# Two alternating PSUM banks for row group 2 of the products, and a new order of pooling, in a recommender kernel on one core

**Trace summary.** One profiled execution on the slowest core, in us unless ns is written; L12 is line 12 of the kernel. 1 busy time (PEld: TensorE's weight loads), 2 busy tenths in 40 slices (PEclk: granted clock), 3 DMA queues, 4 the chain that ended last, 5 costly groups with the idle time before them and its releaser, 6 DMA issues.

```text
span 273.0 us, 18351 instructions
## 1 busy us (share of the span) xinstructions
PE 258.4 (95%) x7492; PEld 127.4 (47%) x7492; DVE 208.0 (76%) x1176; ACT 223.2 (82%) x658; POOL 146.7 (54%) x285
## 2 busy tenths in 40 slices
PE   8997999999999999999999999999999999999980
PEld 2324544444454544555445554454544445445540
DVE  0892567877778777787777877778777787777886
ACT  2998878888898888988889888898888988889850
POOL 1300664565555755557555575555665556655562
PEclk9999999999999999999999999999999999999996
DMA  5872766767776777776787777777777776776100
GB/s 200 254 289 62 224 208 186 226 210 232 223 214 213 215 227 228 217 208 204 229 232 214 216 206 226 224 223 214 202 221 233 217 208 206 231 235 209 39 1 10
DMA packets 38195, 54.84 MB, mean 201 GB/s; under 512 B 4240, under 2 KB 37904, under 8 KB 38032
## 3 DMA queue, kind: packets, MB, share of 16 engines
q1 hardware_dynamic: 37872, 54.15, 66.3%
q10 hardware_dynamic: 288, 0.32, 0.3%
HBM read 54.19 MB, written 0.26 MB: 199 GB/s over the span
## 4 chain that ended last, share of the span: by engine, by line
PE 89%; ACT 3%; DVE 3%; DMA 2%; issue 2%; DVEq 0%
PE z_ps L342 27%; PE w_ps L387 25%; PE x_ps L363 18%; PE w_ps L426 6%; PE x_ps L426 6%; ACT act L502 3%; PE z_ps L295 3%; DVE goods L556 2%; DMA act<-w_outer 2%; PE s_ps L342 1%; PE s_ps L295 1%; PE x_ps L295 1%; PE x_ps L308 1%; PE w_ps L295 0%; PE s_ps L426 0%
## 5 line engine op out<-in xcount | busy, mean ns | idle before, releaser
L502 ACT ACTIVATE act<-z_ps,bias 128x200 f32<-128x200 f32 x448 | 149.4, 439 | 34.2 <-PE z_ps L342 17.7
L342 PE MATMUL z_ps<-goods,wm_ring 32*32 32x200 f32 x3584 | 79.6, 339 | 5.7 <-ACT act L502 1.9
L556 DVE CUSTOM_DVE_ANT_0 goods<-w_ps,goods 128x200 f32<-128x200 f32 x122 | 39.8, 364 | 45.2 <-PE s_ps L426 45.2
L263 POOL TENSOR_TENSOR rest<-whole,top 128x200 f32<-128x200 f32 x64 | 36.1, 565 | 66.7 <-DVE top L546 36.7
L556 DVE CUSTOM_DVE_ANT_0 goods<-s_ps,goods 128x200 f32<-128x200 f32 x186 | 60.1, 361 | 0.0
L363 PE MATMUL x_ps<-goods,wx 128*32 128x200 f32 x1024 | 56.7, 338 | 0.2
L387 PE MATMUL w_ps<-act,consts 128*32 128x200 f32 x1024 | 56.6, 339 | 0.3 <-ACT actx L508 0.3
L265 POOL TENSOR_SCALAR mid<-rest,consts 128x200 bf16<-128x200 f32 x64 | 50.1, 783 | 6.3
L342 PEld LDWEIGHTS z_ps<-goods,wm_ring 32*32 32x32 f32 x3584 | 32.1, 103 | 39.3 <-issue 38.6
L241 POOL COPY wx<-wxd 32x96 f32<-32x96 f32 (+1 forms) x88 | 22.9, 260 | 42.3 <-PE x_ps L363 28.1
L556 DVE DVE_READ_ACCUMULATOR2_ANT out_stage<- 128x1 f32 x512 | 42.5, 83 | 0.0
(11 more groups left out here) (45 smaller groups left out, 225.5 us busy)
## 6 DMA issues: line engine op xcount, KB each, us to landing
goods<-goods_t SPq DMA_DIRECT2D x256, 200.0 KB, 2.8
act<-cand_r SPq DMA_DIRECT2D x1, 1024.0 KB, 5.3
act<-cand_u SPq DMA_DIRECT2D x1, 256.0 KB, 2.7
out_t<-out_stage SPq DMA_DIRECT2D x4, 64.0 KB, 2.6
consts<-small ACTq DMA_DIRECT2D x1, 164.5 KB, 5.3
act<-w_outer ACTq DMA_DIRECT2D x1, 144.0 KB, 5.5
pick_sb<-pick SPq DMA_DIRECT2D x1, 128.0 KB, 2.6
```

The costliest lines, as they stand in the source:

```text
L263: nc.gpsimd.tensor_tensor(rest[:, :], whole[:, q % 2, :], top[:, q % 2, :], ALU.subtract).then_inc(part_step, 1)
L342: last = nc.tensor.matmul(z_bank(slot, r)[32 * c:32 * c + 32, N * s:N * s + N], wm_ring[32 * r:32 * r + 32, slot % RING, 4 * s + c, :], go ...
L502: last = nc.scalar.activation(act[:, p % A_SLOTS, r, N * s:N * s + N], z_bank(p, r)[:, N * s:N * s + N], ACT.Sigmoid, bias=bias[:, r, p, s ...
L556: last = nc.vector.tensor_tensor_reduce(goods[:, q % G_SLOTS, v, :], s_banks(q, f)[s][:, N * i:N * i + N], goods[:, q % G_SLOTS, v, :], 1. ...
```

**Timings so far.**

| what | value |
|---|---|
| time, median of 3 | 274.6 us |
| profiled execution: its time, its span | 274.75 us, 273.0 us |
| TensorE busy | 258.4 us, 95% |
| ScalarE busy | 223.2 us, 82% |
| VectorE busy | 208.0 us, 76% |
| GpSimd busy | 146.7 us, 54% |
| TensorE in the chain that ended last | 89% |
| window 120 to 170 us: TensorE busy, granted clock, DMA share | 49.24 of 50 us, 1.00, 0.74 |
| first `products` matmul (s = 0) of two successive pairs | 255.37 and 259.15 us |
| in that pair: spread starts, second half of `products` starts | 255.94 and 256.21 us |
| second spread starts, `row_sums` starts | 256.77 and 257.04 us |

**Task.**

```python
Bs, Ns, Ks = goods.shape                     # 2048, 200, 32 (float32)
outer = jnp.einsum('bi,bnj->bnij', candidate_ad, goods).reshape(Bs, Ns, Ks * Ks)
k_b = jnp.broadcast_to(candidate_ad[:, None, :], (Bs, Ns, Ks))
h1 = jnp.concatenate((k_b, goods, outer), axis=-1)      # 32 * 34 features
act = jax.nn.sigmoid(h1 @ W1 + b1)                       # 36 hidden values
weight = act @ W2 + b2                                   # one weight for each of the 200 rows
out = jnp.sum(goods * weight, axis=1)                    # (2048, 32)
```

**Modification.** Row group 2 of the products, which always wrote bank 2 of `z_ps`, now takes turns by parity of the pair between that bank and `s_ps[0]`; row group 3 takes turns between bank 3 and `s_ps[1]`. In each spread half the second bank is the one of these that the pair before used; the first is `w_ps` or `x_ps`. ScalarE gives `z_read` after row group 1 in place of 2, and a new `z2_read` after row group 2. The wait for the pooling of the spread banks moves from the start of `products` to its row group 2. VectorE pools the two `x_ps` units as the 4th and 5th of the eight; they were the 5th and 6th.

```diff
@@ -104,17 +104,18 @@
         def z_bank(p, r):
-            return z_ps[:, r, :] if r < 3 else (z_ps[:, 3, :], s_ps[0][:, :])[p % 2]
+            return z_ps[:, r, :] if r < 2 or p % 2 == 0 else s_ps[r - 2][:, :]
         def s_banks(q, f):
             if q + LAG >= PAIRS:
                 z0, z1, z2, z3 = (z_ps[:, r, :] for r in range(4))
-                return (((z0, z1), (z2, z3)), ((s_ps[1], x_ps), (z0, z1)), ((z2, z3), (s_ps[1], x_ps)))[q + LAG - PAIRS][f]
-            return ((w_ps, s_ps[1]), (x_ps, z_bank(q + LAG - 1, 3)))[f]
+                return (((z0, z1), (z2, z3)), ((s_ps[0], s_ps[1]), (z0, z1)), ((z2, z3), (s_ps[0], s_ps[1])))[q + LAG - PAIRS][f]
+            return ((w_ps, x_ps)[f], z_bank(q + LAG - 1, 2 + f))
         STEPS = [T_MAIN] + list(range(T_MAIN))
@@ -157,6 +158,7 @@
         z_done = sem("z_done")
         x_done = sem("x_done")
         z_read = sem("z_read")
+        z2_read = sem("z2_read")
         actx_done = sem("actx_done")
         w_done = sem("w_done")
         w_kept = sem("w_kept")
@@ -202,7 +204,7 @@
                 if j == 2:
                     sp.wait_ge(z_done, 4 * i + 4)
                 if j == 3:
-                    sp.wait_ge(z_read, i + 1)
+                    sp.wait_ge(z2_read, i + 1)
             for p in range(PAIRS):
                 for j, v in enumerate(POOLED_ORDER):
@@ -334,10 +336,12 @@
                         pe.wait_ge(z_read, p)
-                    if slot >= LAG + 1:
+                for r in range(4):
+                    if s == 0 and r == 2 and slot >= LAG + 1:
+                        pe.wait_ge(pick_loaded, 16)
+                        pe.wait_ge(pooled[0][1], p)
                         pe.wait_ge(pooled[1][1], p)
-                for r in range(4):
                     for c in range(4):
                         last = nc.tensor.matmul(z_bank(slot, r)[32 * c:32 * c + 32, N * s:N * s + N],
                                                 wm_ring[32 * r:32 * r + 32, slot % RING, 4 * s + c, :],
@@ -396,15 +400,11 @@
                     if slot < PAIRS:
                         pe.wait_ge(w_kept, p)
-                    if 1 <= q and slot < PAIRS:
-                        pe.wait_ge(pooled[0][1], p)
+                        pe.wait_ge(z2_read, p)
                     if slot == PAIRS:
                         pe.wait_ge(z_read, p)
-                    if slot == PAIRS + 1:
-                        pe.wait_ge(pooled[0][1], p - 1)
                     if slot == PAIRS + 2:
                         pe.wait_ge(pooled[1][0], p - 2)
@@ -502,8 +503,10 @@
                         last = nc.scalar.activation(act[:, p % A_SLOTS, r, N * s:N * s + N],
                                                     z_bank(p, r)[:, N * s:N * s + N], ACT.Sigmoid,
                                                     bias=bias[:, r, p, s:s + 1])
+                    if r == 1:
+                        last.then_inc(z_read, 1)
                     if r == 2:
-                        last.then_inc(z_read, 1)
+                        last.then_inc(z2_read, 1)
                 sc.wait_ge(x_done, p + 1)
                 nc.scalar.activation(actx[:, p % A_SLOTS, :], x_ps[:, 0:N], ACT.Sigmoid,
                                      bias=biasx[:, p:p + 1]).then_inc(actx_done, 1)
@@ -545,26 +548,36 @@
                 dve.wait_ge(w_kept, KEPT_FROM + p + 1)
                 nc.vector.tensor_scalar(top[:, p % 2, :], whole[:, p % 2, :], m1, None, ALU.mult).then_inc(top_made, 1)
-            def pool_units(q, f, amid=None):
-                dve.wait_ge(s_done, 2 * q + f + 1)
-                for s in range(2):
-                    if s == 1 and amid is not None:
-                        keep(amid)
-                    for i in range(2):
-                        v = 4 * s + 2 * f + i
-                        u = PAIR_U * q + v
-                        last = nc.vector.tensor_tensor_reduce(
-                            goods[:, q % G_SLOTS, v, :], s_banks(q, f)[s][:, N * i:N * i + N], goods[:, q % G_SLOTS, v, :],
-                            1.0, 0.0, ALU.mult, ALU.add, out_stage[:, u:u + 1])
-                    last.then_inc(pooled[f][s], POOLED_FROM[f][s] + 1 if q == 0 else 1)
+            def pool_unit(q, f, s, i):
+                v = 4 * s + 2 * f + i
+                u = PAIR_U * q + v
+                one = nc.vector.tensor_tensor_reduce(
+                    goods[:, q % G_SLOTS, v, :], s_banks(q, f)[s][:, N * i:N * i + N], goods[:, q % G_SLOTS, v, :],
+                    1.0, 0.0, ALU.mult, ALU.add, out_stage[:, u:u + 1])
+                if i == 1:
+                    one.then_inc(pooled[f][s], POOLED_FROM[f][s] + 1 if q == 0 else 1)
             for p in range(PAIRS + LAG):
                 q = p - LAG
                 if q >= 0:
-                    pool_units(q, 0)
-                    pool_units(q, 1, PAIRS - 1 if p == PAIRS else None)
+                    dve.wait_ge(s_done, 2 * q + 1)
+                    pool_unit(q, 0, 0, 0)
+                    pool_unit(q, 0, 0, 1)
+                    pool_unit(q, 0, 1, 0)
+                    if p >= PAIRS:
+                        pool_unit(q, 0, 1, 1)
+                    dve.wait_ge(s_done, 2 * q + 2)
+                    pool_unit(q, 1, 0, 0)
+                    pool_unit(q, 1, 0, 1)
+                    if p < PAIRS:
+                        pool_unit(q, 0, 1, 1)
+                    if p == PAIRS:
+                        keep(PAIRS - 1)
+                    pool_unit(q, 1, 1, 0)
+                    pool_unit(q, 1, 1, 1)
                 if 1 <= p < PAIRS:
                     keep(p - 1)
```

**Effect.** The kernel now needs 4.5% less time.

| what | before | after |
|---|---|---|
| time, median (four executions each) | 274.94 us | 262.56 us (261.7 to 263.38) |
| ratio to before, 95% interval | | 0.9548 (0.9508 to 0.9587) |
| span of the profiled execution | 273.0 us | 260.5 us |
| period of a pair, median | 3.78 us | 3.57 us |

What follows compares the result with a forecast made beforehand. The prediction took a closed TensorE-ScalarE loop, plus a hold at `x_ps`, to bound the kernel; 0.14 + 0.09 - 0.04 = 0.19 us over some 60 pairs is 11 us, taken as 10.6 us: 264.0 us, range 259.0 to 272.5 us.

Steps and rivals of the forecast that it cites:

- closed loop between TensorE and ScalarE: Products wait for ScalarE's `z_read`: 0.67 + 2.02 + 0.25 + 0.84 = 3.78 us, the whole period; earlier release gives 0.14 us back.
- the x bank: Hold at `x_ps`: x matmuls start 0.06 us after the sixth pooled unit; cost put at 0.09 us a pair.
- time from x to products: TensorE's step from x matmuls to products: 0.96 us, expected at 0.82 us as in the last pair, giving 0.14 us back.
- the rival: The 0.25 us behind `z_read` is TensorE's own change from 128-row to 32-row tiles; mid-product waits stall: 278 us; slower 0.10.
- waits in the middle of the products: Two more waits inside the products cost TensorE's sequencer perhaps 0.04 us.
- nothing else closed first: No other limit before 3.55 us: ScalarE's own work about 3.3 us a pair, the spread-pooling-keeping loop about 3.2 us.

**Why the prediction was right.**

The forecast was 264.0 us in a range of 259.0 to 272.5 us; measured were 262.56 us.

**The main cause: a closed loop between TensorE and ScalarE, opened by the earlier release of the product banks.** Before, TensorE could begin the next pair's products only when ScalarE had read row group 2. From the start of the second half of the products to the first activation went 0.67 us, six activations took 2.02 us, the next products started 0.25 us later, and the first half and a spread took 0.84 us, together 3.78 us, the whole period. Such a sum of steps around a loop always gives the period, so it proves nothing by itself; what pointed to a hold was that only 0.25 us lay between the sixth activation and the products. In the pair of the changed kernel shown above, 0.61 us lie between the end of the activation that is needed (the fourth) and the products. Giving row group 2 alternating banks lets the next pair start when only groups 0 and 1 have been read. The proof is one wait: with the changed kernel's products made to wait for row group 2 again, and all else kept, it took 275.57 us against 275.05 us before the change (ratio 1.0009, interval 0.9992 to 1.0026), with a period of 3.80 us.

**The second cause: the x bank.** The prediction took it that the x matmuls were held by VectorE, which pooled the two units in the x bank as the 5th and 6th of a pair, and put the cost at 0.09 us a pair. They were held 0.10 us (row sums to x went from 1.14 to 1.04 us), and freeing them sooner brought 0.03 us more behind them, 0.13 us in all. What the prediction added up as two separate gains is in truth nested: the x hold costs time only when ScalarE does not hold the products anyway. With the new pooling order alone the kernel before took 274.80 us (no change), because the x matmuls' 0.10 us became 0.11 us more waiting for ScalarE. With everything but the new order the kernel took 270.64 us. So the banks and the earlier release bring 4.4 us by themselves (275.05 - 270.64), and the order brings nothing by itself but 8.1 us on top of them (270.64 - 262.56).

**The time from x to products.** The prediction expected it to fall from 0.96 to 0.82 us, taking the last pair, where a spread follows the x matmuls, as TensorE's own pace. That 0.14 us is what the release by ScalarE gave back: with the earlier release but the old pooling order the median step is 0.82 us, and in the last pair of that kernel the spread follows x by 0.81 us, though ScalarE had released it 0.83 us before. But it is the pace of x matmuls that themselves start out of a wait. With the new order as well they don't wait, their group is 0.86 us long in the median in place of 0.89 us, and the step is 0.79 us. So the term of the sum that was mis-sized is the one for the x bank: 0.09 us predicted, 0.13 us measured (a period of 3.70 us with the old order, 3.57 us with the new). Why the group is 0.03 us longer out of a wait stays open.

**What is left of the rival.** The prediction named TensorE's own change from 128-row to 32-row tiles as the other reading of the gap between x matmuls and products. It can explain little of 0.96 us: eight matmuls of the same 128-row kind take 0.34 us to the next group (245.50 to 245.84 us after), so 16 would take 0.68 us at that rate, and the step is 0.79 us when nothing holds it. By this estimate at most 0.11 us belongs to the change of tiles and whatever else comes with it. The Trainium skill's page "TensorEngine Tiling (Array Packing)", section "Key Properties", says that changing the tiling mode drains TensorE; the trace is consistent with that by these 0.11 us, but no run here isolates it.

**The waits in the middle of the products.** The prediction put them at 0.04 us a pair; they cost 0.06 us in the period (0.57 to 0.63 us). With the two waits for the pooling moved back to the head of the products, and the third left out, they cost at most 0.01 us there, and the kernel took 260.35 us. They are met before the products begin: VectorE's eighth unit is done 0.18 us before. Which of the three waits costs the time was not tried.

**The sum.** 0.14 us by ScalarE's earlier release, 0.13 us by the x bank and 0.06 us lost to the waits in the middle make 0.21 us a pair, and 0.21 x 60 = 12.6 us against 12.4 us measured. The prediction's 0.14 + 0.09 - 0.04 = 0.19 us was 0.04 us short in the second term and 0.02 us in the third, the other way; the two errors partly cancelled. Without the x bank's term the sum is 0.08 us a pair, 4.8 us, against the 4.4 us measured with the old order. That nothing else closed first was right as well: from 54 us on no pair of the changed kernel takes longer than 3.58 us.

**What to carry to other kernels.**

Where one engine is 95% busy, test that figure: follow a loop through another engine (start of the producer, work of the consumer up to the release, way back) and look at the lag between the release and the start that it allows. That the steps add up to the period says nothing, as they always do; a lag that is as short as the way back can be (0.14 to 0.25 us here) says that the loop may set the pace, one of 0.61 us that it doesn't. Then put the wait back alone, or free it alone, and time it. Two waits in one round aren't to be added up: here freeing the earlier one (the x bank) alone gave nothing, freeing the later one (the product banks) alone gave 4.4 us, and both together 12.4 us. When a wait is moved to the middle of a dense run of small matmuls so that it comes later, look whether it would have been met at the head anyway; here the waits in the middle cost 2.2 us and gained nothing.

**What the runs showed of the hardware.**

Waits that had already been met still cost TensorE time between small matmuls: with three of them among 32 matmul instructions that half took 0.63 us, without them 0.57 us. In the kernel whose products were held by ScalarE just before, the same three lengthened it to 0.68 us, while the time from the end of the activation to the first matmul was shorter (0.14 us, against 0.25 us in the kernel before, which has one more wait behind the release there). This looks like a cost that moved with a wait, but it was not tested by itself.

A group of matmuls that starts out of a wait ran longer than one that doesn't: by the profile the 16 x matmuls took 0.89 us (median) in the two kernels with the old pooling order and 0.86 us in the four with the new one.

The first turn of the hardware loop (about 34 to 58 us) runs slower in all kernels. In the changed kernel four pairs between 37 and 50 us took 3.75 to 4.79 us, with TensorE idle in the middle of a half, as its timeline shows:

```profile
41.16 0.68 PE L346 MATMUL z_ps<-goods,wm_ring 32*32 32x200 f32 x27
...
42.55 0.53 PE L346 MATMUL z_ps<-goods,wm_ring 32*32 32x200 f32 x5 [0.71 <-issue]
```

Added up over all pairs of one profiled execution each, the time above the median period is 2.0 us in the kernel before, 2.5 us in the changed one and 4.6 us in the one without waits in the middle, most of it before 60 us. That difference of 2.2 us goes far to explain why the profiled execution of the last is only 1.8 us shorter (spans 260.5 and 258.7 us) and not the 0.06 x 60 = 3.6 us of its period. What causes these stalls stays open.
